# Perceiver block: queries projected once and moved by DMA, single units between half-projections, a new loop table

**Trace summary.** How to read it: one execution, slowest core, us unless ns; L and a number is a source line. 1 busy time by engine, 2 the same in 40 slices (tenths; PEclk the granted TensorE clock), 3 DMA queues, 4 the chain that set the end, 5 groups by cost and what they waited for, 6 DMA issues and landing times.

```text
span 285.7 us, 5982 instructions; the slowest of 8 cores (281.9 to 285.7 us)
## 1 busy us (share of the span) xinstructions
PE 272.0 (95%) x2440; PEld 170.2 (60%) x2440; DVE 214.9 (75%) x309; ACT 183.0 (64%) x242; POOL 41.2 (14%) x71
## 2 busy tenths in 40 slices
PE   6689999988999999999999999999999999999996
PEld 2368877766765655555565555555555554765554
DVE  3585498888899999899888999999985240686351
ACT  2356644432359787887889887888888776561141
POOL 7332527320004000002000000000000000013000
PEclk9899999999999999999999999999999999999999
DMA  6455334221279962479987526600000000000000
GB/s 178 146 162 156 110 129 133 55 84 34 77 123 184 245 112 57 73 139 285 255 171 116 94 37 95 110 2 2 0 2 1 2 2 0 2 0 0 2 1 18
DMA packets 9883, 24.26 MB, mean 85 GB/s; under 512 B 3016, under 2 KB 5640, under 8 KB 8424
## 3 DMA queue, kind: packets, MB, share of 16 engines
q1 hardware_dynamic: 9568, 23.62, 36.4%
q10 hardware_dynamic: 288, 0.27, 0.5%
HBM read 10.93 MB, written 0.13 MB: 39 GB/s over the span
## 4 chain that ended last, share of the span: by engine, by line
PE 82%; DVE 10%; DMA 3%; ACT 2%; issue 1%; SPq 0%; ACTq 0%; DVEq 0%
PE ps L669 21%; PE ps L602 17%; PE ps L655 12%; PE ps L572 9%; DVE pm L1140 7%; PE ps L585 7%; PE ps L547 3%; DMA ctx_raw<-in_ctxT 3%; PE ps L885 3%; PE ps L594 3%; PE ps L903 1%; ACT pT L1005 1%; PE ps L682 1%; PE ps L563 1%; PE ps L558 1%
## 5 line engine op out<-in xcount | busy, mean ns | idle before, releaser
L1140 DVE TENSOR_REDUCE pm<-ps 128x2 f32<-128x1024 f32 (+1 forms) x159 | 154.4, 1011 | 13.5 <-PE ps L602 11.9
L1005 ACT ACTIVATE pT<-ps 128x1024 f32<-128x1024 f32 x128 | 124.5, 1023 | 27.0 <-PE ps L655 23.9
L602 PE MATMUL ps<-kslot,qall 51*128 51x512 f32 x256 | 70.0, 456 | 2.9 <-DVE pm L1140 2.3
L669 PE MATMUL ps<-pT,vall 128*17 128x256 f32 x1024 | 70.5, 383 | 0.1
L655 PE MATMUL ps<-qall,kslot 51*128 51x256 f32 x512 | 57.4, 297 | 0.9 <-ACT pT L1005 0.7
L655 PEld LDWEIGHTS ps<-qall,kslot 51*128 51x128 f32 x512 | 44.5, 185 | 16.9 <-ACT pT L1005 7.9
L602 PEld LDWEIGHTS ps<-kslot,qall 51*128 51x128 f32 x256 | 29.3, 184 | 28.9 <-DVE pm L1140 19.4
L669 PEld LDWEIGHTS ps<-pT,vall 128*17 128x17 f32 x1024 | 22.0, 96 | 26.5 <-issue 7.6
L938 ACT ACTIVATE kp<-ps,cols 128x512 fp32r<-128x512 f32 x16 | 11.0, 687 | 20.0 <-PE ps L572 20.0
L476 POOL CAST mt<-nm 128x4 fp32r<-128x4 f32 x8 | 1.5, 190 | 150.3 <-DVE nm L1146 150.3
L925 ACT ACTIVATE vall<-ps 128x512 f32<-128x512 f32 x16 | 9.9, 620 | 16.0 <-PE ps L585 16.0
(11 more groups left out here) (202 smaller groups left out, 253.8 us busy)
## 6 DMA issues: line engine op xcount, KB each, us to landing
kslot<-kp SPq DMA_DIRECT2D x72, 128.0 KB, 4.2
ctx_raw<-in_ctxT SPq DMA_DIRECT2D x8, 512.0 KB, 4.8
kslot<-kp SPq DMA_DIRECT2D x42, 64.0 KB, 2.3
gu<-in_guT SPq DMA_DIRECT2D x1, 2304.0 KB, 11.9
wd<-in_downT SPq DMA_DIRECT2D x1, 1152.0 KB, 14.5
kslot<-kp SPq DMA_DIRECT2D x12, 32.0 KB, 2.0
bc<-in_rows SPq DMA_DIRECT2D x1, 288.0 KB, 4.6
wlast<-in_wlast SPq DMA_DIRECT2D x1, 258.0 KB, 6.3
```

The source lines that it names most:

```text
L602: return pe.matmul(ps[:, bank, :], qall[rows, pair, qt * P:(qt + 1) * P], kslot[half_slot(pair, kc // 4)][rows, kc % 4 * CH:(kc % 4 + 1) * ...
L669: m = pe.matmul(ps[32 * i:32 * i + HD + 1, 7, 0:T], vall[:, 2 * pair + i // 2, 2 * u + i % 2, :], pT[s % PROBS][:, i, :], start=u == 0, st ...
L1005: act.activation(pT[s % PROBS][:, :, :], ps[:, score_bank(s):score_bank(s) + 2, :].rearrange("p a (j t) -> p (a j) t", j=2), ACT.Exp, scal ...
L1140: dve.tensor_reduce(pm[:, g0:g0 + blocks], ps[:, bank:bank + blocks, :], AX.X, ALU.max).then_inc(sem("unit_read"), 1)
```

**Old kernel.**

| what | value |
|---|---|
| median of 3 runs | 287.04 us (285.2 to 289.85) |
| the profiled execution: its own time | 287.43 us |
| its span on the slowest core (core 2) | 285.7 us |
| spans of the 8 cores | 281.9 to 285.7 us |
| TensorE matmul busy | 272.0 us, 95% |
| VectorE busy | 214.9 us, 75% |
| ScalarE busy | 183.0 us, 64% |
| GpSimd busy | 41.2 us, 14% |
| chain that ended last, by engine | PE 82%, DVE 10%, DMA 3%, ACT 2%, issue 1% |

**Computes.**

```python
x = x + cross_attention(layernorm(x), ctx, ...)  # x (4,256,256), ctx (4,4096,256), 16 heads of 16
x = x + gated_recurrence(layernorm(x), ...)      # scan over tokens, 16 heads
x = x + moe(layernorm(x), ...)                   # 8 experts, top 2, and a shared one

def cross_attention(query, context, mask, Wq, bq, Wkv, bkv, Wout, bout):
    q = query @ Wq + bq
    k, v = split(context @ Wkv + bkv)
    scores = einsum('bhid,bhjd->bhij', q, k) * scale   # masked columns -inf
    return softmax(scores) @ v @ Wout + bout
```

**Modification.**

- The queries are projected with `wq_sb` itself, two projections of 128 columns of Wq in place of eight of the spread weight. The high part stands in `q_high`, the remainder in `q_low`, both as 128 rows (8 heads) a half.
- `qall` is filled by DMA: the first two pairs straight from `q_high` and `q_low` (12 DMAs on ScalarE's queue), the other six pairs through a DRAM tensor `q_parts` (2 writes, 6 reads on SyncE's queue). VectorE sets `qall` to zero, GpSimd sets two rows of it to one. `wqx`, its copies and the `q_cut` operation are gone.
- The first value half is projected ahead of the queries. Among the projections one unit stands behind each key half and one behind each value half, and two behind each of the last four value halves; there are 28 of them as before.
- `LOOP` is a new table, with single letters D, O and U for the centring, the turn of the first 14 heads' output and its projection. One D stands ahead of the last X.

```diff
+Q_PARTS = (0, 1, 0)
-WOVEN = {(3, 0): 2, (3, 1): 2, (4, 0): 2, (4, 1): 2, (5, 0): 2, (5, 1): 2, (6, 0): 2, (6, 1): 3, (7, 0): 3, (7, 1): 2}
-TRAIL = {(6, 0): 2, (6, 1): 2, (7, 0): 2, (7, 1): 0}
+WOVEN = 1
+TRAIL = 2
 LOOP = (
-    "sSWSsPWSSsPWSPSsWSPPSsWSPPsSWSPsSWPPSsWSPPsSWSPsX",
...
-    "sPSWSsPPWSSsPPWSsSPPWSsSPPWSsSPPWSsPSWSSsPSWSPPSX",
-    "PTSSDPPPSSDPPSSTDPPSSPPSSDPPSSDPPSSPPSSPPPP",
+    "WsSSWSSsPSWSsPPWSSsPPWSsPPWSsPSWSsPPWSSsPWSPsSWSPsX",
...
+    "sPSWSsPPSWSsPPWSSsPWSsPSWSsPPWSsPPSWSsPPWSsSPWSPPSDX",
+    "PTSSPPSDSPPSTSDSPPPSSPPSOSPPSSPPSUSSPPPPP",
 )
...
+        def query_rows(a, r, part):
+            row = ROW * a + AUX + HD * r
+            return qall[row:row + HD, 2:PAIRS, :].bitcast(F32), q_parts[part].rearrange("(c a e) t -> a e c t", a=2, e=HD)[a][:, 2:PAIRS, :]
...
             load_chunk(4)
             piece(0, 0, 2)
+            load_chunk(5)
             copy_aux(0, 2)
             piece(1, 0, 2)
-            load_chunk(5)
             load_chunk(6)
             piece(0, 2, 4)
+            for part, tile in enumerate((q_high, q_low)):
+                sp.wait_ge(sem("q_low" if part else "q_high"), NC)
+                sp.dma_start(q_parts[part].rearrange("(g p) t -> p g t", p=P), tile[:, :, :].bitcast(F32)).then_inc(sem(f"q_written{part}"), 16)
+            mask_rows(1)
             load_chunk(7)
+            copy_aux(1, 3)
             piece(1, 2, 4)
-            sp.wait_ge(sem("q_done"), PAIRS)
-            mask_rows(1)
-            copy_aux(1, 3)
+            for a in range(2):
+                for r, part in enumerate(Q_PARTS):
+                    sp.wait_ge(sem(f"q_written{part}"), 16)
+                    sp.dma_start(*query_rows(a, r, part)).then_inc(sem("q_rows_rest"), 16)
...
# GpSimd
+            pool.wait_ge(sem("q_zero"), 1)
+            for a in range(2):
+                pool.memset(qall[ROW * a:ROW * a + 1, :, :].bitcast(F32), 1.0).then_inc(sem("q_ones"), 1)
+            pool.wait_ge(sem("q_ones"), 2)
...
-            for pair in range(PAIRS):
-                query_cut(pair)
             split_low(4)
+            pool.wait_ge(sem("q_proj"), NC)
+            slot_ones(1)
             split_low(5)
-            pool.wait_ge(sem("q_done"), PAIRS)
-            slot_ones(1)
...
# TensorE
+            def project_queries(g):
                 for c in range(NC):
+                    m = pe.matmul(ps[:, 6 + g, 0:T], wq_sb[:, c, g * P:(g + 1) * P], sxnT[:, c, :], start=c == 0, stop=c == NC - 1)
                 m.then_inc(sem("q_proj"), 1)
...
-            project_queries(0)
-            project_queries(1)
-            project_keys(2, 0)
-            project_queries(2)
-            project_queries(3)
-            project_values(0, 0)
-            project_queries(4)
-            project_queries(5)
-            project_values(0, 1)
-            project_queries(6)
-            project_queries(7)
-            project_keys(2, 1)
+            project_values(0, 0)
+            pe.wait_ge(sem("wq_loaded"), 16)
+            pe.wait_ge(sem("ln1T_ready"), 1)
+            for g in range(NC):
+                project_queries(g)
+            project_values(0, 1)
+            for g in range(NC):
+                project_keys(2, g)
             n = 0
             for c in range(3, NCH):
                 for i in range(2):
                     project_keys(c, i)
+                    for _ in range(WOVEN):
+                        unit(n)
+                        n += 1
                     project_values(c - LAG, i)
-                    for _ in range(WOVEN[c, i]):
+                    for _ in range(WOVEN):
                         unit(n)
                         n += 1
...
# ScalarE
+            def first_rows(pair, part):
+                act.wait_ge(sem("q_low" if part else "q_high"), 1)
+                for a in range(2):
+                    for r in range(len(Q_PARTS)):
+                        if Q_PARTS[r] == part:
+                            head, row = HD * (2 * pair + a), ROW * a + AUX + HD * r
+                            act.dma_start(qall[row:row + HD, pair, :].bitcast(F32),
+                                          (q_high, q_low)[part][head:head + HD, 0, :].bitcast(F32)).then_inc(sem(f"q_rows{pair}"), 16)
+            first_rows(0, 0)
             split_high(3)
+            first_rows(0, 1)
             key_high(2, 0)
...
             for c in range(NCH - LAG, NCH):
                 for i in range(2):
-                    if (c, i) == (NCH - 1, 1):
-                        qrow(0)
                     values(c, i)
+            qrow(0)
# VectorE
-            def query(pair):
-                dve.wait_ge(sem("q_cut"), pair + 1)
-                dve.scalar_tensor_tensor(out=qall[:, pair, :], ...)
+            def query_low(g):
+                dve.wait_ge(sem("q_high"), g + 1)
+                dve.scalar_tensor_tensor(out=q_low[:, g, :], in0=ps[:, 6 + g, 0:T], scalar=bq_col[:, g:g + 1],
+                                         in1=q_high[:, g, :].bitcast(F32), op0=ALU.add, op1=ALU.subtract).then_inc(sem("q_low"), 1)
```

More of the change, by code:

```diff
@@ L59 @@
 CB = 2 * NQ
-WOVEN = {(3, 0): 2, (3, 1): 2, (4, 0): 2, (4, 1): 2, (5, 0): 2, (5, 1): 2, (6, 0): 2, (6, 1): 3, (7, 0): 3, (7, 1): 2}
-TRAIL = {(6, 0): 2, (6, 1): 2, (7, 0): 2, (7, 1): 0}
-PRE_UNITS = sum(WOVEN.values()) + sum(TRAIL.values())
+WOVEN = 1
+TRAIL = 2
+PRE_UNITS = 2 * (NCH - 3) * 2 * WOVEN + 2 * LAG * TRAIL
 LOOP = (
-    "sSWSsPWSSsPWSPSsWSPPSsWSPPsSWSPsSWPPSsWSPPsSWSPsX",
[L69 to L74, removed]
-    "PTSSDPPPSSDPPSSTDPPSSPPSSDPPSSDPPSSPPSSPPPP",
+    "WsSSWSsPSWSsPPWSSsPPWSsPPWSsPSWSsPPWSSsPWSPsSWSPsX",
+    "WPsSSWPPSsWSPPsSWSPPSWsSPPWSSTPWSsPPWSSsPPWSsPSWSPsX",
+    "WPsSSWPPsSWPPsSWSPsSWSsPPWSSsPPWSTPSWSsPPWSSsPPWSsSPWX",
+    "sPSWSsPPSWSsPPWSPsSWSPPSWsSPPSWSsPPSWSsPPWSSTPWSsPX",
+    "WPsSSWPPsSWPPsSWSsPSWSsPPSWSsPPWSSsPPWSTSPWSsPSWSPsX",
+    "WPPSSWsPPSWSsPPSWsSPPWSSsPPWSTSPWSsPSWPSsSWPPPWSsSPWX",
+    "sPSWSsPPSWSsPPWSSsPWSsPSWSsPPWSsPPSWSsPPWSsSPWSPPSDX",
+    "PTSSPPSDSPPSTSDSPPPSSPPSOSPPSSPPSUSSPPPPP",
 )
-DRAINED = ("centre0", "centre1", "centre2", "turn_on", "wout")
 def make_units():
@@ L87, in make_units @@
     assert left == list(range(left[0], PAIRS * BLOCKS))
-    at, count = left[0], {k: 0 for k in "SPTXD"}
+    at, count = left[0], {k: 0 for k in "SPTXDOU"}
     for what in "".join(LOOP):
@@ L91, in make_units @@
             n = 2 if what == "W" and at + 1 < PAIRS * BLOCKS else 1
-            order.append(("U", len(units)))
+            order.append(("unit", len(units)))
             units.append((at, n))
@@ L101, in make_units @@
         count[what] += 1
-    assert at == PAIRS * BLOCKS and count == {"S": STEPS, "P": STEPS, "T": PAIRS - 1, "X": PAIRS - 1, "D": len(DRAINED)}
+    assert at == PAIRS * BLOCKS and count == {"S": STEPS, "P": STEPS, "T": PAIRS - 1, "X": PAIRS - 1, "D": 3, "O": 1, "U": 1}
     return units, order
@@ L110 @@
 PIECE_START = {p * BLOCKS + CB * c0: f"piece{p}_{c0}" for p, c0, _ in FIRST_PIECES}
-DRAIN_TURNS = [n for n in range(LAST_BLOCKS + 1, len(UNITS))]
 WARM = {"first": 26, "acc": 3, "x1": 2, "x1T": 2, "gates": 9, "scan": 3, "mix": 4, "ln3": 7, "copy": 3}
@@ L129, in build @@
         ps = top.enter_context(nc.psum_tensor("ps", [P, 8, 512], F32))
+        q_parts = nc.dram_tensor("q_parts", (2, D, T), F32)
         x_sb = sb("x_sb", [P, NQ, D])
@@ L139, in build @@
         mhalf = sb("mhalf", [P, NQ])
-        cols = sb("cols", [P, NC + PAIRS + 4])
-        bk_col, bq_col, low_col = cols[:, 0:NC], cols[:, NC:NC + PAIRS], cols[:, NC + PAIRS:NC + PAIRS + 1]
-        half_rows, not_first = cols[:, NC + PAIRS + 1:NC + PAIRS + 3], cols[:, NC + PAIRS + 3:NC + PAIRS + 4]
+        cols = sb("cols", [P, 2 * NC + 3])
+        bk_col, bq_col = cols[:, 0:NC], cols[:, NC:2 * NC]
+        half_rows, not_first = cols[:, 2 * NC:2 * NC + 2], cols[:, 2 * NC + 2:2 * NC + 3]
         zerob = sb("zerob", [P, P], BF16)
         scratch = ExitStack()
-        q_high = [sb(f"q_high{i}", [P, T], F32R, scope=scratch) for i in range(2)]
+        q_high = sb("q_high", [P, NC, T], F32R, scope=scratch)
         scratch.close()
@@ L157, in build @@
         scratch = ExitStack()
-        q_cut = [sb(f"q_cut{i}", [P, T], scope=scratch) for i in range(2)]
+        q_low = sb("q_low", [P, NC, T], F32R, scope=scratch)
         scratch.close()
@@ L161, in build @@
         mean_of = sb("mean_of", [P, P])
-        sb("behind_q_cut", [P, P])
+        sb("behind_q_low", [P, P])
         region = ExitStack()
@@ L212, in build @@
         kslot2 = sb("kslot2", [P, HALF], F32R, scope=loop)
-        scratch = ExitStack()
-        wqx = sb("wqx", [P, NC, PAIRS * P], scope=scratch)
-        scratch.close()
         kslot3 = sb("kslot3", [P, HALF], F32R, scope=loop)
@@ L283, in build @@
         LATE = (8 + HPB) * 16
+        Q_ROWS = 16 * 2 * len(Q_PARTS)
         def key_bank(c):
@@ L438, in split_low @@
                                    ALU.subtract).then_inc(sem("ctx_low_rest"), 1)
[L440 to L451, removed]
```

(122 more changed lines are left out.)

**After the run.** The edit cost 1.5% of the run time.

The changed kernel takes 291.01 us (median of 12 runs), the kernel before 286.01 us in the same comparison; the ratio is 1.015, 95% interval 1.0119 to 1.0181: about 4.3 us slower, where 8.5 us faster was forecast.

What follows compares the result with a forecast made beforehand. TensorE and VectorE together were taken to bound the kernel until 87 us, TensorE alone in the loop; 5.9 + 4 + 1 - 2 = 8.9 us off 287.04, predicted as 278.5 us, 8 times in 10 between 275 and 284.

Steps and rivals of the forecast that it cites:

- The query projection gives 5.9 us: Query projection ahead of the loop: projecting once leaves 8 of 32 matmul records, so about 5.9 of 7.8 us goes.
- A half (one key and one value half-projection, two units) takes 3.67 us of TensorE with single units between: Ten key and value halves before the loop: 1.57 + 1.43 + 0.67 = 3.67 us each, paced by TensorE, not VectorE's maxima.
- Even spacing brings 4 us in the stretch from the first keys of chunk 3 to the loop: Ten halves and eight trailing reads make 46.6 us against 53.5 before; of that 6.9 us, 4 us was counted.
- The hand-over to the loop stays serial, and nothing new is counted for it: Into the loop: negated maximum, its turn, copy to query row and first Exp stay serial, so not all 6.9 us comes.
- The drain gives 1 us: Drain: one centring of 1.06 us moves into TensorE's 1.02 us wait for an Exp ahead of the last pair; 1 us gained.
- The small DMAs of the query rows give back 2 us: Before unit 0: row DMAs on ScalarE's queue, with GpSimd's ones and possibly misfitting unit tables, give back 2 us.
- The strongest way to the other side: Twelve small DMAs delay unit 0 by 4 to 6 us, the loop table stalls every pair; kernel stays at 283 to 285.

**Why the prediction was wrong.**

Forecast was 278.5 us with a 70% chance of a gain over 2%; the kernel became 1.5% slower. The main cause is the new placement of the units (with the two units that open the new table), not the query path: with the query path alone, and placement and table as before, the kernel took 283.33 us (0.9908 of the kernel before), with all of the change it is at 1.015. The placement loses in two places, about as much in each: a unit between keys and values exposes two more changes between kinds of matmul in every half (about 4 us), and the units in a row at the hand-over to the loop let TensorE's granted clock fall to one half (about 4 us).

- *The query projection gives 5.9 us.* Right: it takes 1.74 us where it took 7.8. First keys to first unit became 5.2 us shorter by the median core, of which 1.43 us is only that the first unit now stands ahead of a value half. The 3.8 us that are left are close to the 3.9 that this step and that of the DMAs, 5.9 less 2, come to.
- *A half (one key and one value half-projection, two units) takes 3.67 us of TensorE with single units between.* This step failed. That figure was read from halves with the two units side by side; with a unit behind the keys and one behind the values it is 4.06 us. The value half behind a unit takes 1.62 us in place of 1.43, and two units apart take 0.85 in place of 0.66: each of the two further changes between the kinds of matmul costs about 0.19 us, and ten halves lose some 4 us (3.6 by the traces, from the first keys of chunk 3 to VectorE's last read ahead of the loop). With the units side by side again the half was 3.66 us and the ratio fell from 1.015 to 0.998.
- *Even spacing brings 4 us in the stretch from the first keys of chunk 3 to the loop, out of 53.5 us before less 46.6.* Failed with it, and for a second reason: the two lengths don't end at the same place. The 46.6 us stop at VectorE's last read ahead of the loop; the 53.5 run to 87.0 us, 4.2 us into the loop, whose first score matmuls stand at 82.8 us. To that last read the kernel before takes 49.2 us. The 46.6 also leave out the reads of the last half's two units, some 2.4 us, which stand ahead of the eight trailing ones. So even halves of 3.67 us had almost nothing to bring, and with the units side by side the stretch took 48.8 us on cores whose clock had not fallen near 30 us. The two units that moved from the halves to the end change little: each had made its half 1.6 us longer, and from the last keys to the first turn it now takes 12.1 us where it took 9.5.
- *The hand-over to the loop stays serial, and nothing new is counted for it.* This step left out the clock, a loss as large as that of the halves (1.4% of the time against 1.7%, too close to tell apart). Two trailing units and the two that open the new table (W and s) follow each other, and each can start only when VectorE has read the unit two before it; TensorE is busy 2.35 of 4 us there, and then the granted clock is 0.50 for 7 to 14 us, on all eight cores. The first head pair takes 24.8 us, not 20.5. With idle matmuls in these waits and nothing else changed, the clock stayed at 1.00 there, the first pair took 21.8 us and the kernel 287.13 us (ratio 1.0006): about 4 us. The Trainium skill ("TensorE: Matmul & The Clock Gate", What's actually happening) says that the array's clock is gated by how busy the engine has been lately, between a full and a half rate; the trace of the changed kernel agrees, with 1.00 and 0.50.
- *The drain gives 1 us.* Right in direction: the loop behind the first pair and the drain together are 1.9 us shorter in every trace with the new table in which the clock kept 1.00 there (140.3 against 142.2). No run separates the moved centring from the rest of the table.
- *The small DMAs of the query rows give back 2 us.* The size was right, 2.2 us: with the query path alone the first turn came 3.7 us earlier, out of 5.9. The mechanism was there too: six issues of about 0.6 us hold ScalarE up, and with it whatever of the chunk split and the key evacuation stands behind them; on several cores TensorE falls to half clock near 30 us as well. Moving the split of chunk 3 ahead of the issues brought no gain that shows (ratio 1.0157). With GpSimd issuing, the first turn came 1.3 us earlier, because the next thing to arrive, the key rows of unit 0, was nearly as late.
- *The strongest way to the other side* named that issue, with a wait of 4 to 6 us ahead of the first unit, and a loop table that stalls in every pair. Neither was the cause; losses of the placement were not among my rivals, so the range ended below the result.

The changed kernel's slowest core also stands further from the others (3.3 us over the median core, 1.1 before), in part since half-clock stretches last longer on some cores: from the first keys to the last projection the cores now differ by up to 3.0 us, where all but one were within 0.1 us before. That a whole-kernel time is that of the slowest core adds some 2 us to a loss of 2.5 us by medians.

What stays open: why such a change costs 0.19 us. The weight loads show where it is lost, not why. In the changed kernel the load of the first value matmul behind a unit starts with the matmul, the next loads 0.12 us ahead of theirs:

```profile
36.03 0.19 PEld L583 LDWEIGHTS ps<-wv_high,ctx_high 128*128 128x128 f32 x1 [0.24 <-issue]
36.04 0.38 PE L583 MATMUL ps<-wv_high,ctx_high 128*128 128x256 f32 x1
36.14 0.19 PEld L583 LDWEIGHTS ps<-wv_high,ctx_low 128*128 128x128 f32 x1
...
36.26 0.28 PE L583 MATMUL ps<-wv_high,ctx_low 128*128 128x256 f32 x1
```

In the kernel before, where the value half follows the key half directly, the load is 0.23 us ahead:

```profile
41.92 0.19 PEld L585 LDWEIGHTS ps<-wv_high,ctx_high 128*128 128x128 f32 x1
42.15 0.28 PE L585 MATMUL ps<-wv_high,ctx_high 128*128 128x256 f32 x1
```

So behind a unit the load isn't hidden. The Trainium skill ("TensorE: Matmul & The Clock Gate", Step-by-step: what each phase is for) says that loads are pulled ahead of running matmuls where the row groups don't conflict or the load goes to the background buffer; no run here tells whether one of the two fails between a matmul of 51 rows and one of 128.

**What to carry to other kernels.**

Don't take the length of an interleaved stretch from its parts: read a stretch that has the same changes between kinds of matmul in it, and count the changes (here 0.19 us each). When a new stretch is weighed against an old one, end both at the same event: here one end lay 4.2 us inside the loop. Wherever a new order leaves TensorE with nothing but short matmuls that each wait for another engine's read, look at the granted clock behind the place; work moved into it, even idle matmuls, can be worth more than what it costs. And a DMA issue takes time on the engine that issues it: put it on an engine that nobody waits for, and then see which arrival is next.

**What the runs showed of the hardware that was not expected.**

- Two or three waits for VectorE of 0.5 to 0.8 us each, within some 3 us, stood around the fall of the granted clock to 0.50 on every core, with no longer wait there; in the kernel before the same stretch, with 3.93 of 4 us busy, kept 1.00.
- The length of the half-clock stretch differs from core to core in one execution: the same first pair took 23.8 to 26.6 us.
- A wait that looks alike needn't cost the clock: with GpSimd issuing, one core's TensorE was busy 1.91 of 4 us from 24 to 28 us and stayed at 1.00, where in the changed kernel 2.51 of 4 us were followed by 0.58.
- Issuing one 16 KB DMA took ScalarE's queue 0.60 us in the median (0.51 to 0.72 for most, up to 2.7) and GpSimd's 0.49 us (0.76 for the first).
